# An image loaded by chunks, and fewer warming products: four transfers instead of two for x of image pair 0, and a wait for each chunk

## The chip, the core and the metric

The kernel runs on one core of a Trainium2 chip. The metric is the device time in microseconds (us) of one execution. A core has a matrix engine (TensorE, PE in the profile, with its weight loads as PEld), VectorE (DVE), ScalarE (ACT), GpSimd (POOL) and SyncE (SP). SP, ACT and POOL also issue the transfers (DMAs) between HBM and the on-chip memory SBUF; in the rows their issues stand under SPq, ACTq and POOLq. TensorE writes to PSUM, from where DVE and ACT read. Each engine works through its own instructions in order, and semaphores make one wait for another.

## What is computed

The input x is 4 images of 64 channels and 32 x 32 positions in float32. Two layers follow each other, each with a residual:

```python
x = x + _L0_conv_ref(_ln_c(x), wq, wk, wv, rel_x, rel_y)   # 7x7 windowed attention after a norm over channels
t = _to_tokens(x)
t = t + _L0_ffn_ref(_ln_t(t), ...)                         # 33 data-dependent steps of attention and feed-forward
x = _from_tokens(t, x)
```

The norm over channels is what the change is next to:

```python
def _ln_c(v, eps=1e-06):
    m = jnp.mean(v, axis=1, keepdims=True)
    s = jnp.var(v, axis=1, keepdims=True)
    return (v - m) / jnp.sqrt(s + eps)
```

## The kernel before

**Layout.** Two images share the 128 partitions: channels of one in partitions 0 to 63 (`C` is 64), channels of the other in 64 to 127. The tile `x2` (called `x` in the trace) holds two such pairs, 1024 positions each. The work on positions goes by chunks of 512 columns, j = 0 to 3: chunks 0 and 1 are the first pair ("image 0" in the code, `x2[:, 0]`), 2 and 3 the second. Chunk j covers 16 image rows.

**The start.** SP issues the load of `mean_w`, then the lower half of pair 0 (line 252), two of the four `spread_w` loads, the lower half of pair 1 (line 255), the other two, and then `wv_bd`, masks and one-hot keys. ACT issues `eye`, the upper half of pair 0 (line 812), `wqk`, `wq_nat`, `rel_tab` (lines 813 to 815), and the upper half of pair 1 (line 816); only then does it load its table of functions (line 783). The semaphore `x0_loaded` counts 16 for each of the two halves of pair 0, `t_loaded` 16 for each of the three small tables, `x1_loaded` 16 for each half of pair 1.

**Warming products.** TensorE first multiplies a tile of zeros, `idle_in`, which DVE has set (lines 379 to 381). There are four products of 512 columns. A float32 product appears in the trace as two passes, each with its own weight load, so these are eight passes. Their results are read by nobody.

**The norm.** `centre(j)` (line 346) multiplies chunk j by a matrix that subtracts the mean over channels; the result lies in PSUM. ACT squares it (`square`, line 787), `variance` (line 356) averages the squares on TensorE, ACT takes the root (line 808), DVE the reciprocal (line 1087), and `spread` (line 369) gives it to all channels. DVE's `scale` (line 1104) multiplies it with ACT's copy of the centred chunk.

**TensorE's order** (lines 434 to 456) is written out by hand: centre(0), centre(1), variance of chunk 0, `tables()` (lines 387 and 389, which wait for `t_loaded`), variance of chunk 1, `fold_keys()` (line 396), centre(2) (waits for `x1_loaded`), spread of chunks 0 and 1, centre(3), variance of chunks 2 and 3, then 64 small bias products (lines 425 and 428), queries, and the attention.

Of the kernel before, what the change touches and what calls it, by code (L numbers as in the profile page):

```python
# [29 lines left out]
P = 128  # L30
C = 64
HH, WW = 32, 32
# [29 lines left out]
def build(nc, x, w_qk, w_q, w_v, bias_tables, key_onehot, masks, ident, mean_mat, spread_mat, iotas,  # L62
          attn_mask, ffn_mask, attn_pack, ffn_w1, ffn_pack, out):
    with ExitStack() as ctx:
        def sb(name, shape, dt=F32):
            return ctx.enter_context(nc.sbuf_tensor(name, shape, dt))

        def sem(name):
            return ctx.enter_context(nc.semaphore(name))

        ps = ctx.enter_context(nc.psum_tensor("ps", [P, 8, 512], F32))
# [6 lines left out]
        idle_in = sb("idle_in", [P, 512])  # L78
# [15 lines left out]
        x2 = sb("x2", [P, 2, HH, WW])  # L94
# [49 lines left out]

        next_steps = nc.dram_tensor("next_steps", (NOPS, NB + 1), I32, kind="Internal").ap()

        names = """x0_loaded x1_loaded eye_loaded w_loaded c_loaded m_loaded t_loaded mean_loaded s_loaded zeroed w_zeroed eps_set
            idle_set centre_ready centred centre_copied squared var_ready std_ready normed wk_turned wk_copied tab_ready tab_copied masks_set pads_set k_loaded keys_set q_ready q_copied
            v_ready v_copied bias_ready bias_added v_staged scores_ready
            negmax_ready exp_done rinv_ready probs_ready probs_turned pt_copied v_turned  # L150
# [6 lines left out]
        S = {n: sem(n) for n in names}  # L157

        x_parts = [[x[2 * h + b2] for h in range(2)] for b2 in range(2)]
# [89 lines left out]
        @block.sync  # L249
        def _(sp):  # L250
            sp.dma_start(mean_w[:], mean_mat).then_inc(S["mean_loaded"], 16)
            sp.dma_start(x2[0:C, 0], x_parts[0][0]).then_inc(S["x0_loaded"], 16)
            for r in range(2):
                if r == 1:
                    sp.dma_start(x2[0:C, 1], x_parts[1][0]).then_inc(S["x1_loaded"], 16)
                for odd in range(2):
                    sp.dma_start(spread_w[C * r:C * r + C, odd, :],
                                 spread_mat[C * r:C * r + C, 2 * (2 * r + odd), :]).then_inc(S["s_loaded"], 16)
            sp.wait_ge(S["w_zeroed"], 1)
            for h in range(2):  # L260
                sp.dma_start(wv_bd[C * h:C * h + C, C * h:C * h + C], w_v).then_inc(S["w_loaded"], 16)
            for h in range(2):
                for y in range(2):
                    sp.dma_start(masks_in[C * h + 32 * y:C * h + 32 * y + 32, :],
                                 masks[C * y:C * y + 32, :]).then_inc(S["c_loaded"], 16)
            for h in range(2):
                sp.dma_start(onehot[C * h:C * h + C], key_onehot[:, 0:KR, :]).then_inc(S["k_loaded"], 16)
            sp.wait_ge(S["table_ready"], 1)
            sp.dma_start(next_steps, ahead_i[:]).then_inc(S["table_spilled"], 16)
            sp.wait_ge(S["table_spilled"], 16)  # L270
            sp.dma_start(table[:], next_steps.rearrange("p n -> (p n)").unsqueeze(0)
                         ).then_inc(S["table_loaded"], 16)


            def attention(a, f, ev, row):
                sp.wait_ge(S["fold_d"], a + 1)
                sp.dma_start(wa[:], attn_pack[bass.ds(row, 1)].rearrange("o c k d -> (o c) k d")
                             ).then_inc(S["aw_loaded"], 16)

            def feed_forward(a, f, ev, row):  # L280
                sp.wait_ge(S["ffn_done"], f + 1)
                for h in range(2):
                    sp.dma_start(w1d[C * h:C * h + C, :],
                                 ffn_w1[bass.ds(row, 1)].rearrange("o c k -> (o c) k")
                                 ).then_inc(S["fw_loaded"], 16)
                sp.dma_start(w2p[:], ffn_pack[bass.ds(row, 1)].rearrange("o p k -> (o p) k")
                             ).then_inc(S["fw_loaded"], 16)

            load_next, run, sections = routing(sp)
            load_next()  # L290
            run(attention, feed_forward)

            base = sp.snap(4 * sp.snap(sections()))
            for j in range(4):
                sp.wait_ge(S["summed"], base + j + 1)
                sp.sem_inc(S["passed"], 1)
                for h in range(2):
                    sp.dma_start(o_parts[j // 2][h][:, (j % 2) * 512:(j % 2) * 512 + 512],
                                 osum[C * h:C * h + C, j * 512:j * 512 + 512]).then_inc(S["stored"], 16)
            sp.wait_ge(S["stored"], 16 * 8)  # L300
# [42 lines left out]
        def _(pe):  # L343
            def centre(j, bank=None):

                nc.tensor.matmul(ps[:, j if bank is None else bank, :], centre_w[:], x2f[:, j * 512:j * 512 + 512],  # L346
                                 start=True, stop=True).then_inc(S["centred"], 1)

            def variance(k, j):

                bank, at = VAR_AT[k][j]
                pe.wait_ge(S["squared"], 4 * k + j + 1)
                if k == 0 and j >= 2:
                    pe.wait_ge(S["normed"], j - 1)
                for s in range(4):
                    mm = nc.tensor.matmul(ps[32 * s:32 * s + 32, bank, at:at + P], mean_w[:, P:P + 32],
                                          sq[:, j * 512 + P * s:j * 512 + P * s + P], start=True, stop=True)
                mm.then_inc(S["var_ready"], 1)
# [18 lines left out]
                                     start=True, stop=True)  # L377

            pe.wait_ge(S["idle_set"], 1)
            for i in range(4):  # L380
                nc.tensor.matmul(ps[:, 6, :], idle_in[:, 0:P], idle_in[:], start=True, stop=True)  # L381

            def tables():

# [49 lines left out]
            pe.wait_ge(S["centre_ready"], 1)  # L434
            pe.wait_ge(S["x0_loaded"], 32)
            centre(0)
            centre(1)
            variance(0, 0)
            tables()
# [340 lines left out]
        def _(act):  # L780
# [28 lines left out]
                                     bias=eps_c[:, k:k + 1]).then_inc(S["std_ready"], 1)  # L809

            act.dma_start(eye[:], ident).then_inc(S["eye_loaded"], 16)
            act.dma_start(x2[C:P, 0], x_parts[0][1]).then_inc(S["x0_loaded"], 16)
            act.dma_start(wqk[:], w_qk).then_inc(S["t_loaded"], 16)
            act.dma_start(wq_nat[:], w_q).then_inc(S["t_loaded"], 16)
            act.dma_start(rel_tab[:], bias_tables).then_inc(S["t_loaded"], 16)
# [626 lines left out]
```

## Time and profile before

| | |
|---|---|
| median of 3 runs | 239.64 us (239.6 to 239.88) |
| the profiled execution, its own time | 239.32 us |
| its span, as the profile counts it | 237.2 us |
| TensorE busy | 222.1 us, 94% of the span |
| first product that uses x starts at | 7.08 us |

The span runs from the first to the last recorded instruction; 2.1 us of the execution lie outside it. All times of the trace are counted from the span's start. The profiled execution is 0.32 us shorter than the median of the timed runs. A busy share says how much of the span an engine was at work; the chain of waits, followed back from the last instruction, says which engine's work set the end.

### The profile page before, as it was taken

What the parts mean: (1) busy time and instruction counts of PE and PEld (TensorE: products, weight loads), DVE (VectorE), ACT (ScalarE), POOL (GpSimd) and SP (SyncE); (2) the same over time, 40 slices, a digit from 0 to 9 for tenths busy, and PEclk for the clock granted to TensorE, in tenths of its full rate; (3) what the DMA queues carried; (4) which work ended last, traced back from release to release, by engine and by line L of the source; (5) the groups of instructions that cost most, each with busy time, mean ns of one, the idle gap of its engine ahead of it and who ended that gap; (6) DMA issues with size and microseconds to landing.
All of it is one profiled execution on the core that took longest, in us unless ns stands there. A gap on an engine that the chain in (4) does not pass through costs nothing.

```text
span 237.2 us, 5409 instructions
## 1 busy us (share of the span) xinstructions
PE 222.1 (94%) x1995; PEld 153.4 (65%) x1996; DVE 158.4 (67%) x294; ACT 156.1 (66%) x304; POOL 26.2 (11%) x37
## 2 busy tenths in 40 slices
PE   7999799999899979999999999999999999998991
PEld 3376477666667665422666778887888888885230
DVE  1387456667757754664869999877779778743642
ACT  2573824767687785554589978699777777773641
POOL 9600321212121006200000000000000000000000
PEclk9999999999999999999999999999999999999999
DMA  5600000000000000001000000000000000000016
GB/s 148 146 3 0 3 6 0 3 0 3 19 15 3 1 3 0 0 4 39 7 3 0 1 3 0 3 1 3 0 3 0 3 0 1 3 3 0 0 34 145
DMA packets 3151, 3.60 MB, mean 15 GB/s; under 512 B 1077, under 2 KB 2229, under 8 KB 3126
## 3 DMA queue, kind: packets, MB, share of 16 engines
q1 hardware_dynamic: 2486, 2.59, 4.6%
q10 hardware_dynamic: 544, 0.66, 1.1%
q8 instruction: 16, 0.26, 0.5%
q14 instruction: 9, 0.07, 0.1%
q0 software_dynamic: 96, 0.00, 0.0%
HBM read 2.21 MB, written 1.05 MB: 14 GB/s over the span
## 4 chain that ended last, share of the span: by engine, by line
PE 77%; ACT 10%; DVE 7%; issue 5%; DVEq 0%; ACTq 0%
PE ps L680 12%; PE ps L666 12%; PE ps L645 12%; PE ps L733 6%; PE ps L747 6%; PE ps L507 4%; PE ps L495 4%; PE ps L469 3%; PE ps L381 2%; DVE negmax L1152 2%; ACT prob L862 2%; PE ps L346 2%; PE ps L425 2%; PE ps L369 2%; PE ps L626 2%
## 5 line engine op out<-in xcount | busy, mean ns | idle before, releaser
L999 ACT COPY arena<-ps 128x1024 f32<-128x1024 f32 x32 | 32.3, 1010 | 16.1 <-PE ps L666 15.9
L645 PE MATMUL ps<-h_st,g_st 128*128 128x512 f32 x128 | 38.7, 424 | 0.7 <-ACT late L947 0.4
L1249 DVE TENSOR_REDUCE negmax<-ps 128x1 f32<-128x1024 f32 x32 | 38.4, 1218 | 1.4 <-PE ps L645 1.3
L947 ACT ACTIVATE late<-ps,negmax 128x1024 f32<-128x1024 f32 x32 | 35.8, 1119 | 4.9 <-DVE negmax L1249 4.4
L666 PE MATMUL ps<-eye,late 128*128 128x128 f32 x256 | 33.5, 274 | 0.6 <-DVE late L1259 0.2
L666 PEld LDWEIGHTS ps<-eye,late 128*128 128x128 f32 x256 | 29.1, 140 | 6.9 <-DVE late L1259 2.7
L680 PE MATMUL ps<-arena,late 128*64 128x128 f32 x512 | 31.5, 276 | 1.1 <-ACT arena L999 1.1
L680 PEld LDWEIGHTS ps<-arena,late 128*64 128x64 f32 x512 | 27.6, 137 | 3.8 <-issue 2.2
L862 ACT ACTIVATE prob<-ps,negmax 128x308 f32<-128x308 f32 x32 | 16.3, 514 | 20.9 <-DVE negmax L1152 20.9
L645 PEld LDWEIGHTS ps<-h_st,g_st 128*128 128x128 f32 x128 | 21.8, 188 | 8.9 <-issue 3.2
L1259 DVE TENSOR_SCALAR late<-late,rinv 128x1024 f32<-128x1024 f32 x32 | 24.1, 754 | 1.1
L507 PE MATMUL ps<-prob_t,v_key 103*64 103x128 f32 x192 | 14.0, 281 | 4.5 <-ACT arena L852 1.1
L325 POOL TENSOR_TENSOR v_st<-arena,ones_c 128x308 f32<-128x308 f32 x16 | 11.9, 747 | 55.9 <-PE ps L484 38.0
L1152 DVE TENSOR_REDUCE negmax<-ps 128x2 f32<-128x616 f32 x16 | 12.7, 796 | 6.2 <-PE ps L474 6.2
L1014 ACT ACTIVATE arena<-ps,w2p 128x512 f32<-128x512 f32 x16 | 11.0, 688 | 7.2 <-PE ps L733 7.2
L733 PE MATMUL ps<-h,w1d 64*128 64x512 f32 x64 | 15.5, 614 | 0.0
L1161 DVE TENSOR_SCALAR prob<-prob,rinv 128x308 f32<-128x308 f32 x32 | 15.0, 509 | 0.6
L507 PEld LDWEIGHTS ps<-prob_t,v_key 103*64 103x64 f32 x192 | 10.2, 136 | 7.8 <-ACT arena L852 1.7
L747 PE MATMUL ps<-arena,w2p 128*64 128x512 f32 x64 | 15.1, 602 | 0.0
L873 ACT COPY prob_t<-ps 103x384 f32<-103x384 f32 x32 | 13.7, 483 | 1.6 <-PE ps L495 1.4
L495 PE MATMUL ps<-eye,prob 128*103 128x128 f32 x96 | 14.4, 287 | 0.2 <-DVE prob L1161 0.2
L1256 DVE RECIPROCAL rinv<-rowsum 128x1 f32<-128x1 f32 x32 | 5.2, 161 | 13.1 <-ACT late L947 12.2
(125 smaller groups left out, 314.8 us busy)
## 6 DMA issues: line engine op xcount, KB each, us to landing
out<-osum SPq DMA_DIRECT2D x8, 128.0 KB, 2.4
x<-in_x SPq DMA_DIRECT2D x2, 256.0 KB, 5.2
x<-in_x ACTq DMA_DIRECT2D x2, 256.0 KB, 5.8
onehot<-in_key_onehot SPq DMA_DIRECT2D x2, 133.0 KB, 2.8
w1d<-in_ffn_w SPq DMA_DIRECT2D x4, 64.0 KB, 2.2
w2p<-in_ffn_pack SPq DMA_DIRECT2D x2, 65.5 KB, 1.9
spread_w<-in_spread_mat SPq DMA_DIRECT2D x4, 32.0 KB, 5.5
mean_w<-in_mean_mat SPq DMA_DIRECT2D x1, 96.0 KB, 2.3
```

The lines of the kernel that those rows point to most:

```text
L495: mm = nc.tensor.transpose(ps[0:CH, 4 + h, c * P:c * P + P], prob[:, pp, h, c * CH:c * CH + CH], eye[:])
L507: mm = nc.tensor.matmul(ps[C * h:C * h + C, 7, 0:P], v_key[0:CH, pp, c, C * h:C * h + C], prob_t[0:CH, pp, h, c, :], start=(c == 0), stop= ...
L645: mm = nc.tensor.matmul(ps[:, 2 * h + c, :], g_st[:, b2, h, q0:q0 + P], h_st[:, b2, h, part, c * 512:c * 512 + 512], start=(part == 0), st ...
L666: mm = nc.tensor.transpose(ps[:, bank + i, (c % 4) * P:(c % 4) * P + P], pr[:, n % 2, c * P:c * P + P], eye[:])
L680: mm = nc.tensor.matmul(ps[C * h:C * h + C, 7, cols], vk[:, g // 2, c, C * h:C * h + C], prt[:, g % 2, h, c, cols], start=(c == 0), stop=( ...
L733: mm = nc.tensor.matmul(ps[:, set0 + 2 * h + c, :], w1d[C * h:C * h + C, c * P:c * P + P], h2[C * h:C * h + C, t * 512:t * 512 + 512], sta ...
L747: mm = nc.tensor.matmul(ps[C * h:C * h + C, set0 + bank, :], w2p[:, c * C:c * C + C], hid[t % 2][:, 2 * h + c, :], start=(i == 0), stop=(i ...
L862: ins = nc.scalar.activation(prob[:, pp, h, 0:NKEY], ps[:, 2 * pp + h, 0:NKEY], ACT.Exp, bias=negmax[:, pp, h:h + 1], accum_out=rowsum[:, ...
L947: nc.scalar.activation(pr[:, n % 2, :], ps[:, 2 * (n % 2):2 * (n % 2) + 2, :], ACT.Exp, bias=negmax[:, 0, n % 2:n % 2 + 1], accum_out=rows ...
L999: nc.scalar.copy(prt[:, n // 8 % 2, n % 2, :, q0:q0 + P], ps[:, bank:bank + 2, :].rearrange("p b (c q) -> p (b c) q", c=4)).then_inc(S["s_ ...
L1249: nc.vector.tensor_reduce(negmax[:, 0, n % 2:n % 2 + 1], ps[:, 2 * (n % 2):2 * (n % 2) + 2, :], mybir.AxisListType.XY, ALU.max, negate=Tru ...
L1259: nc.vector.tensor_scalar(pr[:, n % 2, :], pr[:, n % 2, :], rinv[:, 0, n % 2:n % 2 + 1], None, ALU.mult).then_inc(S["s_prob"], 1)
```

## The change

The two transfers of pair 0 become four. SP and ACT each load rows 0 to 15 of their half (chunk 0) with `x0_loaded`, and rows 16 to 31 (chunk 1) with a new semaphore, `xb_loaded`. TensorE waits for `x0_loaded` ahead of centre(0) as before, and newly for `xb_loaded` ahead of centre(1). The warming products go from four of 512 columns to two of 512 and one of 256.

```diff
@@ block.sync
-            sp.dma_start(x2[0:C, 0], x_parts[0][0]).then_inc(S["x0_loaded"], 16)
+            sp.dma_start(x2[0:C, 0, 0:16], x_parts[0][0][:, 0:16]).then_inc(S["x0_loaded"], 16)
+            sp.dma_start(x2[0:C, 0, 16:HH], x_parts[0][0][:, 16:HH]).then_inc(S["xb_loaded"], 16)
@@ block.tensor
-            for i in range(4):
-                nc.tensor.matmul(ps[:, 6, :], idle_in[:, 0:P], idle_in[:], start=True, stop=True)
+            for n in (512, 512, 256):
+                nc.tensor.matmul(ps[:, 6, 0:n], idle_in[:, 0:P], idle_in[:, 0:n], start=True, stop=True)
@@ block.tensor
             pe.wait_ge(S["centre_ready"], 1)
             pe.wait_ge(S["x0_loaded"], 32)
             centre(0)
+            pe.wait_ge(S["xb_loaded"], 32)
             centre(1)
@@ block.scalar
-            act.dma_start(x2[C:P, 0], x_parts[0][1]).then_inc(S["x0_loaded"], 16)
+            act.dma_start(x2[C:P, 0, 0:16], x_parts[0][1][:, 0:16]).then_inc(S["x0_loaded"], 16)
+            act.dma_start(x2[C:P, 0, 16:HH], x_parts[0][1][:, 16:HH]).then_inc(S["xb_loaded"], 16)
```

On ACT's queue at the start of the program, before (names in brackets are the semaphores waited for):

```order
L811 DMA eye<-in_ident 128x128
L812 DMA x<-in_x 64x1024
L813 DMA wqk<-in_w_qk 64x128
L814 DMA wq_nat<-in_w_q 64x64
L815 DMA rel_tab<-in_bias_tables 64x98
L816 DMA x<-in_x 64x1024
L783 ACT_TABLE_LOAD
```

and now (line numbers have moved by up to 3):

```order
L813 DMA eye<-in_ident 128x128
L814 DMA x<-in_x 64x512
L815 DMA x<-in_x 64x512
L816 DMA wqk<-in_w_qk 64x128
L817 DMA wq_nat<-in_w_q 64x64
L818 DMA rel_tab<-in_bias_tables 64x98
L819 DMA x<-in_x 64x1024
L785 ACT_TABLE_LOAD
```

The loads of `wqk`, `wq_nat`, `rel_tab` and pair 1, and the table load, now stand behind one more issue. On SP the loads of `spread_w` and pair 1 do likewise.

On TensorE at the start, before:

```order
2 L381 MATMUL ps<-idle_in 128x512 [waits idle_set]
3 L381 MATMUL ps<-idle_in 128x512 x3
4 L346 MATMUL ps<-x,centre_w 128x512 [waits x0_loaded,centre_ready]
5 L346 MATMUL ps<-x,centre_w 128x512
6 L356 MATMUL ps<-sq,mean_w 32x128 [waits squared]
7 L356 MATMUL ps<-sq,mean_w 32x128 x3
8 L387 MATMUL ps<-eye,wqk 64x64 [waits eye_loaded,t_loaded]
```

and now:

```order
2 L382 MATMUL ps<-idle_in 128x512 [waits idle_set]
3 L382 MATMUL ps<-idle_in 128x512
4 L382 MATMUL ps<-idle_in 128x256
5 L347 MATMUL ps<-x,centre_w 128x512 [waits x0_loaded,centre_ready]
6 L347 MATMUL ps<-x,centre_w 128x512 [waits xb_loaded]
7 L357 MATMUL ps<-sq,mean_w 32x128 [waits squared]
8 L357 MATMUL ps<-sq,mean_w 32x128 x3
9 L388 MATMUL ps<-eye,wqk 64x64 [waits eye_loaded,t_loaded]
```

The second centring product has a wait of its own; nothing behind it has moved.

## Rows read from the trace of the kernel before

**Rows 1.** The page: busy us (share) and instructions, granted clock, chain by engine.

```profile
PE 222.1 (94%) x1995; PEld 153.4 (65%) x1996; DVE 158.4 (67%) x294; ACT 156.1 (66%) x304; POOL 26.2 (11%) x37
...
PEclk9999999999999999999999999999999999999999
...
PE 77%; ACT 10%; DVE 7%; issue 5%; DVEq 0%; ACTq 0%
```

**Rows 2.** The chain of waits in order of time: start us, us, what.

```profile
1.44 5.63 PE ps L381 x8
7.07 0.01 issue
7.08 1.96 PE ps L346 x4
9.03 0.36 PE ps L356 x8
9.39 0.17 PE ps L387
...
10.49 1.05 PE ps L346 x2
```

**Rows 3.** Timeline of weight loads: start us, us, engine line op [idle before].

```profile
2.46 0.33 PEld L381 LDWEIGHTS ps<-idle_in 128*128 128x128 f32 x1 [0.52 <-issue]
...
5.02 0.33 PEld L381 LDWEIGHTS ps<-idle_in 128*128 128x128 f32 x1 [0.52 <-issue]
...
5.62 0.19 PEld L381 LDWEIGHTS ps<-idle_in 128*128 128x128 f32 x1 [0.27 <-issue]
...
6.05 0.19 PEld L381 LDWEIGHTS ps<-idle_in 128*128 128x128 f32 x1 [0.24 <-issue]
...
7.05 0.30 PEld L346 LDWEIGHTS ps<-x,centre_w 128*128 128x128 f32 x2 [0.81 <-issue]
...
8.01 0.19 PEld L346 LDWEIGHTS ps<-x,centre_w 128*128 128x128 f32 x1 [0.24 <-issue]
```

**Rows 4.** Timeline of the queues of ACT and SP, and of ACT, same columns.

```profile
1.19 0.56 ACTq L812 DMA_DIRECT2D x<-in_x  x1
...
1.78 0.87 ACTq L813 DMA_DIRECT2D wqk<-in_w_qk  x1
...
3.34 0.62 ACTq L815 DMA_DIRECT2D rel_tab<-in_bias_tables  x1
...
3.71 1.24 SPq L257 DMA_DIRECT2D spread_w<-in_spread_mat  x2
3.99 0.62 ACTq L816 DMA_DIRECT2D x<-in_x  x1
...
4.64 1.28 ACT L783 ACT_TABLE_LOAD   x1 [4.51 <-issue]
...
8.21 0.60 ACT L787 ACTIVATE sq<-ps 128x512 f32<-128x512 f32 x1 [2.08 <-PE ps L346]
```

**Rows 5.** DMA issues: KB each, median us from issue to landing.

```profile
x<-in_x SPq DMA_DIRECT2D x2, 256.0 KB, 5.2
x<-in_x ACTq DMA_DIRECT2D x2, 256.0 KB, 5.8
onehot<-in_key_onehot SPq DMA_DIRECT2D x2, 133.0 KB, 2.8
...
spread_w<-in_spread_mat SPq DMA_DIRECT2D x4, 32.0 KB, 5.5
...
rel_tab<-in_bias_tables ACTq DMA_DIRECT2D x1, 24.5 KB, 5.7
```

**Rows 6.** Stretches: PE, PEld, DVE, ACT, POOL busy, clock, DMA share, GB/s.

```profile
2.00:4.00 2.00, 2.00 (x3) 0.66 (x2) 0.29 (x1) 0.00 (x0) 2.00 (x4) 1.00 0.56 131
4.00:6.00 2.00, 2.00 (x4) 0.85 (x3) 0.00 (x0) 1.35 (x2) 2.00 (x2) 1.00 1.04 299
6.00:8.00 2.00, 1.99 (x5) 0.68 (x4) 0.00 (x0) 0.13 (x1) 2.00 (x2) 1.00 1.04 216
```

More of the change, by code:

```diff
@@ L145, in build @@
         next_steps = nc.dram_tensor("next_steps", (NOPS, NB + 1), I32, kind="Internal").ap()
-        names = """x0_loaded x1_loaded eye_loaded w_loaded c_loaded m_loaded t_loaded mean_loaded s_loaded zeroed w_zeroed eps_set
+        names = """x0_loaded xb_loaded x1_loaded eye_loaded w_loaded c_loaded m_loaded t_loaded mean_loaded s_loaded zeroed w_zeroed eps_set
             idle_set centre_ready centred centre_copied squared var_ready std_ready normed wk_turned wk_copied tab_ready tab_copied masks_set pads_set k_loaded keys_set q_ready q_copied
```

## The prediction

> **What bounds the kernel now.** I read the page first. TensorE is busy for 94% of the span and carries 77% of the chain of waits [rows 1], so a change in the first microseconds counts only if it brings TensorE's later work forward: 228 of the 237 us lie behind the tables at 9.3 us and hold no changed instruction. The chain in order of time shows what sets the start [rows 2]: eight warming passes from 1.44, then at 7.08 the four passes of centre(0) and centre(1), the first variance at 9.03, the tables at 9.39 (the chain's figure; the instruction itself starts at 9.32, where its predecessors still drain), and so on to centre(2) at 10.49, with almost no gap. The row to see there is the "issue" of 0.01 us at 7.07: TensorE seems never to wait for x. The weight loads tell more [rows 3]. A warming pass starts its successor's load every 0.86 us up to 5.02, after 0.60 us at 5.62, and then after 0.43 at 6.05. These are the two levels of TensorE's clock, 1.2 and 2.4 GHz: the granted clock of rows 1 and 6 is full throughout, but the passes show the lower level until about 5.4 (of the 0.60 us from 5.02, 0.34 at the lower level and 0.26 at the upper make up one pass), with the engine at work without a break since 1.44. By this beat the last pass starts at 6.48 and its columns are in by 6.91, while the weights of centre(0) are loaded at 7.05. So TensorE waited 0.14 us for something, and the upper half of pair 0 landed at 1.19 + 5.8 = 6.99 [rows 4, 5]. Warming and loading end within 0.1 us of each other, and both have to be shortened for centre(0) to start earlier. The change does both.
>
> **Part 1, fewer warming products.** Before: 8 passes, columns in at 6.91. Now four full passes, which as before end at 5.02, and two half passes, which are the columns of one full pass: 5.02 to 5.62 [rows 3]. TensorE is free at 5.62, a removal of 1.29 us. What hid this work until now was the wait for x.
>
> **Part 2, chunk 0 lands alone.** Each of the four transfers has 128 KB. A transfer of that size on quiet queues took 2.8 us (133 KB) [rows 5], which from an issue at 1.19 would be 4.0; the other bound is the old landing, 6.99. The DMA engines are at 0.56 of their time from 2 to 4 us and full from then on [rows 6], so neither bound is excluded; I take their middle, 5.5, less 0.1 for the quiet start: 5.4. With 0.06 us from landing to weight load (6.99 to 7.05), centre(0) starts at the later of 5.62 and 5.46, so at 5.6, against 7.05; bounds 5.6 and 7.05.
>
> **Part 3, chunk 1 lands.** The bytes ahead of it are those ahead of the old landing, its issue is one issue (0.56 us [rows 4]) later. Bounds 6.99 and 7.55; I take 7.1, since the DMA engines are full then (share 1.04 [rows 6]) and bytes, not issues, set the pace. The new wait holds TensorE with variance(0), the tables and all else queued behind. centre(1) starts at 7.05 to 7.61, where before it started at 8.01 [rows 3]. Its two passes take 0.86, the variance 0.36, so TensorE would reach the tables at 8.3 to 8.85 instead of 9.32. ACT is not in the way: its table load moves from 4.64 to 5.20 and with the 0.2 us activation behind it is done by 6.7, when centre(0) ends (5.6 + 1.1); its first square starts at 6.8 instead of 8.21 [rows 4] and is over before centre(1) is.
>
> **Part 4, what is late next.** The tables wait for `rel_tab`, which was issued at 3.34 and landed 5.7 later, at 9.04 [rows 4, 5]; before, this came 0.28 us ahead of need. It can't come earlier, and it stands behind the added issue. If it lands where it did, the tables start at 9.04 + 0.06 = 9.10, a gain of 0.22 us and the cap of this change in this execution. If its landing moves with its issue, by 0.56, they start at 9.66, a loss of 0.34; if the issue behind the added one takes 0.87 rather than 0.56, as that of `wqk` did, a loss of 0.65. Between these, the DMA share is 1.04 from 4 to 8 us with the same bytes to move, which speaks for the first; that every transfer on this queue took 5.7 or 5.8 us from its issue [rows 5] speaks for the second. I take 9.2, near the first: tables at 9.26, a gain of 0.06. The page "DMA: Bandwidth & Descriptors" of the Trainium skill, section "Queues, rings and completion order", says that a semaphore's increment lands only after every earlier write of that DMA engine, whichever queue it came from. By that rule the landing of `rel_tab` follows the bytes and not the issue, and the tables would start at 9.10. No row of the trace shows the rule itself.
>
> The next waits behind are covered if only just: the upper half of pair 1 landed at 3.99 + 5.8 = 9.79 and would land by 10.35 at the latest, against centre(2)'s 10.42 (10.49 in the chain [rows 2]); the last `spread_w`, issued at about 3.71 + 0.62 = 4.33, landed by 9.8 and would by 10.4 [rows 4, 5], and is wanted only behind centre(2), at 11.5 [rows 2]. From the tables on TensorE is in one piece up to the biases, so the end moves by what the tables move.
>
> **Sum.** Against the profiled execution: 239.32 - 0.06 = 239.26, with bounds -0.22 and +0.65. The timed median is 0.32 us above the profiled execution. If that difference has nothing to do with the start, the median becomes 239.58. But one thing in the start can differ between executions: the moment when the clock rises. Each warming pass on the lower level costs 0.43 us more, and in the kernel before there are eight ahead of centre(0), so a rise that comes 0.6 us later costs 0.3. The new kernel's warming, which starts at 2.46 - 0.85 = 1.61 by its beat, ends by 1.61 + 5 x 0.855 = 5.9 wherever the clock rises, and the wait for `rel_tab` at 9.1 absorbs slow passes before it. I count half of the 0.32 as of this kind: 239.58 - 0.16 = 239.42, so **239.4 us**, a change of -0.1%.
>
> **Rivals.**
> *The clock rises late in most timed runs (faster).* Then the old kernel pays in full and the new one does not. At the most, all eight old passes go at the lower level and end at 1.61 + 6.84 = 8.45 instead of 6.91, 1.5 us later. With the whole 0.32 as such a delay and `rel_tab` at its old landing, the new median is 239.64 - 0.32 - 0.22 = 239.1; where the old kernel's other runs are slower than these three, the gain is larger still. For it: all three timed runs are slower than the profiled one, by 0.28 to 0.56. Against: three runs within 0.28 us of each other. The Trainium skill's page "TensorE: Matmul & The Clock Gate", Part 1, says that the moment of the change varies from run to run by about half a microsecond; one trace can't show this.
>
> *The small tables land late (on the slower side).* Place: `tables()` on TensorE. Price: landing shift less 0.22, at most 0.65. It decides from a shift of 0.22 us on, and exceeds what can be told from no change from 0.7 us on. For it the even 5.7 us of every row of ACT's queue. Time: 239.58 + 0.06 + 0.34 = 239.98 without a clock effect. The skill's page on DMA, section "Rules for kernel authors", advises one large transfer instead of several small ones; here that costs an issue on each of two queues.
>
> *The clock stays down (slower).* TensorE is free at 5.62, 0.25 us behind the rise at about 5.4, and then has work in pieces: 0.86 at 5.6, a gap to 7.1, 0.86, a gap from 8.3 to 9.1. Where the rise would have come later than 5.6, a gap comes ahead of it, and the rise may come later yet. It decides from where the lower level lasts beyond 8 us: each pass there costs 0.43, and the work from 9.1 to centre(2) would double, some 1.5 us in all: 241.
>
> *The change doesn't do what it says.* Chunk 0 lands hardly ahead of chunk 1, since two queues and the transfers behind share the same engines. Then centre(0) starts near 6.9 and centre(1) at 7.8, the tables wait all the same for `rel_tab`, and the time is that of the forecast within 0.1.
>
> **Chances.** Forecast, with tables between 9.1 and 9.5: 0.50. Late rise, 239.1 or less: 0.22. Tables late, 239.98: 0.15. Clock stays down: 0.05. Hardly split: 0.08. About 0.2% (0.48 us) is what a measurement can tell from no change. Faster by more than that needs 239.16 or less: most of the late rise and a little of the forecast's lower part, 0.27. Slower by more needs 240.12 or more: a part of the late tables and the clock that stays down, 0.11. The rest, 0.62, is within. The range leaves out the far late rise and the two slow tails: 239.0 to 239.95.
>
> **What would show it.** Right: centre(0)'s weight load near 5.7, centre(1)'s product near 7.1, a first square near 6.8, a gap of TensorE of over 0.5 us ahead of the tables (line 388), which then start 0.05 to 0.1 us behind the landing of `rel_tab`, between 9.1 and 9.5. Passes of 0.43 us for centre(0). Wrong: the tables start at 8.8 or before (then `rel_tab` does not bound, or lands earlier); or they start on time and the end moves by another amount, which would mean that the end is not tied to them; or passes of 0.86 us in centre(1).

## The result

The changed kernel takes 238.56 us (median of 20 runs) against 239.57 us of the kernel before (20 runs); the ratio is 0.997, with a 95% interval of 0.9955 to 0.9984. A second measurement on another occasion gave 238.70 against 239.73, ratio 0.9953 (0.9941 to 0.9965). The forecast was 239.4, with a range of 239.0 to 239.95. By the medians the kernel is faster by 1.0 us, by the ratio's interval by 0.4 to 1.1 us, and the time lies below the range.

The profiled execution took 238.53 us, its span is 236.4 us; before, 239.32 and 237.2. This is the chain of waits of the changed kernel in order of time (start us, us, what), which answers to [rows 2]:

```profile
3.98 4.55 DMA rel_tab<-in_bias_tables
8.54 0.04 issue
8.58 0.24 PE ps L388
8.82 0.32 PE ps L390 x4
...
9.76 1.05 PE ps L347 x2
```

The chain no longer comes through the warming and centring products. It comes from the queue of ACT, over the transfer of `rel_tab`, to the tables, which start at 8.58 where they started at 9.39 in the chain and 9.32 by the instruction. centre(2) follows at 9.76 instead of 10.49. TensorE's weight loads and products with what they waited for in the brackets [rows 3]:

```profile
4.17 0.32 PEld L382 LDWEIGHTS ps<-idle_in 128*128 128x128 f32 x1 [0.52 <-issue]
...
4.73 0.19 PEld L382 LDWEIGHTS ps<-idle_in 128*128 128x128 f32 x1 [0.24 <-issue]
...
5.72 0.30 PEld L347 LDWEIGHTS ps<-x,centre_w 128*128 128x128 f32 x2 [0.81 <-issue]
5.75 2.01 PE L347 MATMUL ps<-x,centre_w 128*128 128x512 f32 x4 [0.43 <-DMA x<-in_x]
...
6.64 0.30 PEld L347 LDWEIGHTS ps<-x,centre_w 128*128 128x128 f32 x2 [0.62 <-DMA x<-in_x]
6.89 0.60 ACT L789 ACTIVATE sq<-ps 128x512 f32<-128x512 f32 x1
...
8.58 0.24 PE L388 MATMUL ps<-eye,wqk 64*64 64x64 f32 x1 [0.46 <-DMA rel_tab<-in_bias_tables]
```

centre(0) at 5.75, centre(1) at 6.64 by its weights, the first square at 6.89, and the wait of 0.46 us ahead of the tables: the picture of the prediction, but shifted. And these are its DMA issues (KB each, median us from issue to landing), beside [rows 5]:

```profile
x<-in_x SPq DMA_DIRECT2D x2, 128.0 KB, 4.2
x<-in_x ACTq DMA_DIRECT2D x2, 128.0 KB, 4.1
x<-in_x SPq DMA_DIRECT2D x1, 256.0 KB, 4.6
x<-in_x ACTq DMA_DIRECT2D x1, 256.0 KB, 4.7
...
spread_w<-in_spread_mat SPq DMA_DIRECT2D x4, 32.0 KB, 4.5
...
rel_tab<-in_bias_tables ACTq DMA_DIRECT2D x1, 24.5 KB, 4.6
```

`rel_tab` was issued 0.64 us later than before (3.98 for 3.34; the forecast counted 0.56), but landed 4.6 us from its issue and not 5.7: at 8.54 and not at 9.04.

### The profile page after: what moved, and what is told of

Read it like the earlier page. It is cut to its first block, busy times and chain, and to the rows that moved or that the text cites. A ratio compares the mean times of both kernels' runs of the same rounds, so it can differ in the third digit from the quotient of the medians.

```text
span 236.4 us, 5407 instructions
## 1 busy us (share of the span) xinstructions
PE 220.4 (93%) x1993; PEld 152.8 (65%) x1994; DVE 158.4 (67%) x294; ACT 156.2 (66%) x304; POOL 26.2 (11%) x37
## 4 chain that ended last, share of the span: by engine, by line
PE 74%; ACT 10%; DVE 7%; issue 5%; DMA 2%; ACTq 1%; DVEq 0%
PE ps L682 12%; PE ps L668 12%; PE ps L647 12%; PE ps L735 6%; PE ps L749 6%; PE ps L509 4%; PE ps L497 4%; PE ps L471 3%; DVE negmax L1155 2%; ACT prob L865 2%; PE ps L426 2%; DMA rel_tab<-in_bias_tables 2%; PE ps L370 2%; PE ps L628 2%; PE ps L486 1%
```

## The first four experiments: each part alone, and both kernels again

All times are medians; "before" in this series is 239.73 us (29 runs). The ratio is that of the run to this "before", with its 95% interval in brackets.

**The kernel before, again.**

> The kernel before, once more, for a second trace of it. In the first trace rel_tab landed at 9.04 us and the tables started at 9.32; in the changed kernel they landed at 8.54 and started at 8.58. Theory A (the split itself makes the small loads land earlier): rel_tab lands at 9.0 within 0.15 again. Theory B (landings differ between executions by half a microsecond, whatever the kernel): it may land anywhere from 8.4 to 9.1, and the clock's rise too may come elsewhere than at 5.4. Time 239.0 to 239.9.

239.60 us, ratio 0.9995 (0.9979 to 1.0012). The weight loads of its trace:

```profile
5.02 0.34 PEld L381 LDWEIGHTS ps<-idle_in 128*128 128x128 f32 x1 [0.52 <-issue]
5.87 0.34 PEld L381 LDWEIGHTS ps<-idle_in 128*128 128x128 f32 x1 [0.52 <-issue]
6.72 0.34 PEld L381 LDWEIGHTS ps<-idle_in 128*128 128x128 f32 x1 [0.52 <-issue]
7.51 0.44 PEld L346 LDWEIGHTS ps<-x,centre_w 128*128 128x128 f32 x2 [0.45 <-issue]
```

and its chain:

```profile
1.44 6.48 PE ps L381 x8
7.92 1.72 PE ps L346 x4
9.64 0.36 PE ps L356 x8
10.00 0.17 PE ps L387
```

Here the passes keep the beat of 0.85 us up to 6.72, where in the first trace they were at 0.43 from 5.62 on. The clock rose at about 7 us instead of 5.4, after the same unbroken work since 1.44. Warming ended at 7.92 instead of 7.07 in the chain, and the tables started 0.61 us later. The span is 237.8, 0.6 more. `rel_tab` landed 6.1 us from its issue, at 9.4, later than either theory allowed: landings do scatter by some tenths of a microsecond.

**The changed kernel, again.**

> The changed kernel, once more, for a second trace. Theory A: rel_tab lands at 8.5 within 0.15, the tables start 0.05 behind it. Theory B: it lands elsewhere, up to 9.1, and the tables follow it. Under both the tables start right behind the landing. Time 238.1 to 239.0, with a run near 240.3 among them if the clock can stay down.

238.70 us, ratio 0.9953 (0.9941 to 0.9965). Its trace, too, has a late rise, and its chain reads:

```profile
1.44 4.64 PE ps L382 x6
6.08 2.42 PE ps L347 x4
8.51 0.35 PE ps L357 x8
8.86 0.17 PE ps L388
```

Warming is five full passes' worth of columns. It cost 4.64 us here against 3.88 in the first trace (from 1.44 to the 0.43 us wait that ends at 5.75), and centre(0) ran on the lower level: the rise came at about 7.4 us, against about 4.4. Still the tables start at 8.86, only 0.28 later. The kernel before lost 0.61 between its two traces, where the rise moved from about 5.4 to about 7. `rel_tab` landed after 4.7 us, at 8.7, and the chain no longer comes through it.

**Only the split.**

> Four transfers and both waits, but the four warming products of 512 columns as before. If the gain needs both parts: TensorE is busy with warming until 6.5 to 6.9, centre(0) starts there instead of 5.7, centre(1) right behind, tables at 8.6 to 9.0; 238.7 to 239.2. If the early landing of rel_tab (theory A) is all: within 0.3 of the changed kernel. If the gain is in the warming alone: 239.5.

```diff
-            for n in (512, 512, 256):
-                nc.tensor.matmul(ps[:, 6, 0:n], idle_in[:, 0:P], idle_in[:, 0:n], start=True, stop=True)
+            for i in range(4):
+                nc.tensor.matmul(ps[:, 6, :], idle_in[:, 0:P], idle_in[:], start=True, stop=True)
```

239.59 us, ratio 0.9988 (0.9973 to 1.0004). The time is the one that was expected if the gain were in the warming alone (239.5), but the next run rules that out. `rel_tab` landed at 3.98 + 4.9 = 8.9, but the rise was late and the warming in the way:

```profile
1.44 6.42 PE ps L382 x8
7.87 1.72 PE ps L347 x4
```

**Only the shorter warming** (the same lines of the change, with x of pair 0 in two transfers).

> The shorter warming alone, x of pair 0 in two transfers. Theory A: centre(0) still waits for x at 6.99, nothing is gained where the clock had risen early: 239.4 within 0.3. Theory B with a late rise as the cause: 0.3 to 0.6 faster than before, 239.0. If short warming is what lets the clock stay down in some runs, one in ten of these is near 241 as well.

239.62 us, ratio 1.0009 (0.9989 to 1.0030). Its chain:

```profile
1.18 5.81 DMA x<-in_x
7.00 0.14 issue
7.13 1.95 PE ps L346 x4
```

TensorE waits for x from the end of the warming to 7.1 us, and the tables stand at 9.44. Five of its 12 runs took 240.56 to 241.2 us, so its interval is wide.

So neither part does anything that can be measured, and both together give 1.0 us. Warming and the wait for x end at nearly the same time; each part removes one of them and leaves the other.

## The next four: what the split does, and what the warming does

"Before" in this series is 239.67 us (30 runs).

**All four transfers are waited for ahead of centre(0).**

> The changed kernel, but centre(0) waits for all four transfers of pair 0. If the gain is the faster landing alone: rel_tab lands 4.6 to 4.9 us from its issue (8.6 to 8.9), pair 0 is complete at 6.6, centre(0) starts at 6.65, the tables at about 8.85, 0.1 to 0.3 later than in the changed kernel: 238.8 median. If centring chunk 0 early carries the gain: 1.0 us later, 239.4 to 239.6. If gaps keep the clock down: more runs near 240.3 than the 2 in 26 of the changed kernel, since the gap from 5.6 to 6.65 is in one piece.

```diff
             pe.wait_ge(S["x0_loaded"], 32)
+            pe.wait_ge(S["xb_loaded"], 32)
             centre(0)
-            pe.wait_ge(S["xb_loaded"], 32)
             centre(1)
```

238.98 us, ratio 0.9976 (0.9948 to 1.0004). By the medians it keeps 0.7 us of the 1.0, so centring chunk 0 ahead of chunk 1 would be worth about 0.3; but its interval overlaps those of the changed kernel and reaches no gain at all. In its trace the last transfer of pair 0 landed at 6.9, the products started at 7.05 and the tables at 9.36, which is no better than before; `rel_tab` took 5.1 us. Its 12 runs go from 238.4 to 241.1, so this one trace is a poor measure of the kernel.

**Split by channels instead of by chunks.** Four transfers again, of 32 partitions and rows of 4 KB, and centre(0) waits for all of them.

> Pair 0 in four transfers again, but by channels: 32 partitions and 4 KB rows each, and centre(0) waits for all. Theory size (rows of 4 KB on the DMA queues hold up what stands behind them, rows of 2 KB do not): rel_tab lands 5.6 to 6.1 us from its issue as before, at 9.6 to 10.0, and the tables start there; 239.9 or more. Theory number (more and smaller transfers let the queues' bytes flow earlier): 4.6 to 4.9 as in the changed kernel, 238.8.

```diff
-            sp.dma_start(x2[0:C, 0, 0:16], x_parts[0][0][:, 0:16]).then_inc(S["x0_loaded"], 16)
-            sp.dma_start(x2[0:C, 0, 16:HH], x_parts[0][0][:, 16:HH]).then_inc(S["xb_loaded"], 16)
+            sp.dma_start(x2[0:32, 0], x_parts[0][0][0:32]).then_inc(S["x0_loaded"], 16)
+            sp.dma_start(x2[32:C, 0], x_parts[0][0][32:C]).then_inc(S["xb_loaded"], 16)
...
             pe.wait_ge(S["x0_loaded"], 32)
+            pe.wait_ge(S["xb_loaded"], 32)
             centre(0)
-            pe.wait_ge(S["xb_loaded"], 32)
```

ACT's two transfers are cut in the same way. 237.95 us (7 runs), ratio 0.9919 (0.9890 to 0.9948). Its median is 0.6 to 0.75 us below those of the changed kernel (238.56, 238.70), though nothing is centred ahead of the rest. `rel_tab` landed 4.2 us from its issue, at 7.8, earlier than under either theory. Length of rows as the cause falls: rows of 4 KB did not hold up anything.

**The variance of chunk 1 ahead of the tables.**

> The changed kernel with the variance of chunk 1 ahead of the tables on TensorE. In the changed kernel's trace TensorE waits 0.46 us for rel_tab while the squares of chunk 1 are ready at 8.40. If the tables bound through rel_tab: 0.1 to 0.3 us faster where the clock rises early, nothing where it rises late; 238.4. If fold_keys, which needs ACT's copy of the tables' first product, is then late: a gap of up to 0.3 behind the tables and no gain, 238.6 to 238.8.

```diff
             variance(0, 0)
+            variance(0, 1)
             tables()
-            variance(0, 1)
```

238.77 us, ratio 0.9950 (0.9926 to 0.9975): as the changed kernel. In its trace `rel_tab` landed at 9.0, 5.0 us from its issue, and the chain shows why the filled gap brought nothing:

```profile
8.57 0.43 PE ps L357 x8
9.00 0.04 issue
9.04 0.24 PE ps L388
9.29 0.32 PE ps L390 x4
9.60 0.04 issue
9.64 0.33 PE ps L397 x4
```

TensorE comes out of the second variance at 9.0 and goes straight into the tables; that variance itself waited for its square. fold_keys starts at 9.64, hardly behind the 0.56 us of the tables, so it was not late either. Whether the swap pays where `rel_tab` lands at 8.5 can't be told from this trace.

**One warming product.**

> The changed kernel with one warming product of 512 columns instead of two and a half; it ends at 3.3 us, and TensorE then sits idle until chunk 0 lands at about 5.6. If the warming products matter through the clock: nearly all runs have the lower level through centre(0) and centre(1), which then end at 8.3 or later, and many have it beyond 9 us, at 240.3 or more; median 239 to 240.5. If the products are only a cost: as the changed kernel, 238.6.

The warming loop is cut to one product of 512 columns. 239.95 us, ratio 1.0016 (0.9991 to 1.0041): all of the gain is gone. The chain:

```profile
1.19 4.20 DMA x<-in_x
5.39 0.14 issue
5.52 3.75 PE ps L347 x4
9.27 0.59 PE ps L357 x8
9.86 0.24 PE ps L388
```

Two of its weight loads, one pass apart:

```profile
6.51 0.34 PEld L347 LDWEIGHTS ps<-x,centre_w 128*128 128x128 f32 x1 [0.52 <-DMA x<-in_x]
7.36 0.34 PEld L347 LDWEIGHTS ps<-x,centre_w 128*128 128x128 f32 x1 [0.52 <-issue]
```

Chunk 0 was there at 5.39, 0.2 earlier than in the traces of the changed kernel, but the four centring passes took 3.75 us instead of 2.0. TensorE had sat idle for the 2.0 us before them, and these passes have the beat of the lower level, 0.85 us. The warming products are no mere cost.

## The last four: how far the split goes

"Before" in this series is 239.66 us (28 runs).

**By channels, again.**

> The kernel of part_split once more, for its time (237.95 from 7 runs) and a second trace. If the split by channels really lands earlier than the split by chunks: all of pair 0 by 5.9 us and rel_tab by 8.0 again; 237.9 to 238.3. If the first trace was a favourable execution: pair 0 by 6.6, rel_tab at 8.5 to 8.9, 238.6.

238.16 us (11 runs), ratio 0.9951 (0.9933 to 0.9968). The median is again below those of the changed kernel, by 0.4 to 0.5 us, but the ratio is that of the changed kernel's second measurement (0.9953): how much this cut gains over the split by chunks isn't settled. Landings repeat the first trace:

```profile
x<-in_x SPq DMA_DIRECT2D x2, 128.0 KB, 3.2
x<-in_x ACTq DMA_DIRECT2D x2, 128.0 KB, 3.5
...
rel_tab<-in_bias_tables ACTq DMA_DIRECT2D x1, 24.5 KB, 4.2
```

and the chain comes through the warming, neither through x nor through `rel_tab`:

```profile
1.45 4.56 PE ps L382 x6
6.01 1.72 PE ps L347 x4
```

The last of pair 0 landed at 1.7 + 3.9 = 5.6 (in the changed kernel at 1.8 + 4.8 = 6.6; before at 7.0). Each issue of a 32-partition transfer takes 0.42 to 0.44 us instead of 0.56, and `rel_tab` is issued at 3.6 and lands at 7.8, ahead of need. The stretches (PE, PEld, DVE, ACT, POOL busy, clock, DMA share, GB/s) of this kernel, for comparison with [rows 6]:

```profile
2.00:4.00 2.00, 2.00 (x3) 0.67 (x2) 0.29 (x1) 0.00 (x0) 2.00 (x4) 1.00 1.04 288
4.00:6.00 2.00, 2.00 (x5) 1.02 (x4) 0.00 (x0) 1.08 (x1) 2.00 (x2) 1.00 1.01 238
```

and of the changed kernel:

```profile
2.00:4.00 2.00, 2.00 (x3) 0.68 (x2) 0.29 (x1) 0.00 (x0) 2.00 (x4) 1.00 0.82 182
4.00:6.00 2.00, 1.57 (x5) 0.79 (x4) 0.00 (x0) 0.72 (x1) 2.00 (x2) 1.00 0.95 260
```

The same stretch of two runs that do half of the change each, only the shorter warming and then only the split:

```profile
2.00:4.00 2.00, 2.00 (x3) 0.67 (x2) 0.29 (x1) 0.00 (x0) 2.00 (x4) 1.00 0.64 183
2.00:4.00 2.00, 2.00 (x3) 0.67 (x2) 0.29 (x1) 0.00 (x0) 2.00 (x4) 1.00 0.46 138
```

From 2 to 4 us the kernel before moved 131 GB/s at a share of 0.56 (141 in its second trace), the changed one 182 (175), the split by channels 288 at full share. It is tempting to read the step from 131 to 182 as the work of the split by chunks, but the two runs above speak against that: the uncut transfers with the shorter warming moved 183, and the split by chunks with the old warming 138. Over all traces the uncut transfers and those by chunks can't be told apart here (131, 141, 173, 183 against 138 and 175 to 206), and among them the rate goes with the length of the warming, for a reason that no run shows. Only the split by channels stands out: 299, 288, 305, and 291 with the old warming. The DMA engines were not full in that stretch before, and transfers of 32 partitions fill it.

**By channels, with the four old warming products.**

> Pair 0 in four transfers by channels, with the four warming products of before. If warming is what hides the earlier landing: TensorE leaves the warming at 6.9 to 8.0, depending on the clock's rise, and the tables start at 8.7 to 9.9: 239.2 to 239.6, as split_only. If the earlier landing pays by itself: 238.5.

239.64 us, ratio 0.9996 (0.9978 to 1.0013). Pair 0 was there by 5.6 again, and centre(0) started only when the warming let it. Even a much earlier x, with `rel_tab` at 7.8, is worth nothing measurable under the old warming.

**Both pairs by channels.**

> Short warming, and both pairs in four transfers by channels. If more transfers of half the size speed up all that is queued, pair 1 lands at 8.3 instead of 8.9, which nobody waits for, and the time is that of part_again within 0.2. If the added issues delay ACT's table load (4.9 to 5.5, done at 7.0) the first square is 0.1 to 0.3 late and the time with it.

238.19 us (6 runs), ratio 0.9939 (0.9919 to 0.9959): as pair 0 alone (238.16 in this series). Its trace has the earliest tables of all, at 7.96, 0.12 ahead of those of part_again.

**Two transfers, and a small one behind each.**

> Pair 0 in two transfers as before, short warming, and on each of the two queues one extra transfer of 4 KB (64 rows of 64 bytes, read by nobody) where the changed kernel has its added issue. If a later issue alone shortens what stands behind: rel_tab lands 4.6 to 5.0 us from its issue, at 8.6 to 9.0, as in the changed kernel. If the split of the large transfer is what counts: 5.6 to 6.1 from its issue, at 9.5 to 10.0, and the tables start there. x itself lands at 6.9 to 7.0 under both; 239.3 under the first, 239.9 under the second.

```diff
             sp.dma_start(x2[0:C, 0], x_parts[0][0]).then_inc(S["x0_loaded"], 16)
+            sp.dma_start(dummy[0:C], ident[0:C, 0:16]).then_inc(S["d_loaded"], 16)
```

and the like on ACT, with the upper half (`dummy` is the tile called `filler`), under the shorter warming. 239.37 us, ratio 0.9987 (0.9970 to 1.0004). `rel_tab` took 5.2 us from its issue at 3.98 and landed at 9.2. In the other three traces with uncut transfers it landed at 8.9, 9.0 and 9.4, in the six with the split by chunks at 8.5, 8.7, 8.7, 8.9, 9.0 and 9.1, in the four with the split by channels at 7.8 three times and once at 7.7. The 5.2 us lie between the two expectations. In this one trace a later issue alone shortened the time from issue to landing, by 0.4 to 0.9 us; it did not bring the landing forward.

## Why the prediction was wrong

**What held.** The end is tied to the start of the tables. Span less the chain's start of the tables is 227.81 us before and 227.82 after, and between 227.7 and 228.0 in all other traces, though the tables start anywhere from 7.96 to 10.00:

| kernel | tables (chain) | span | difference |
|---|---|---|---|
| before, first and second trace | 9.39, 10.00 | 237.2, 237.8 | 227.8, 227.8 |
| changed, first and second trace | 8.58, 8.86 | 236.4, 236.6 | 227.8, 227.7 |
| only the split | 9.94 | 237.7 | 227.8 |
| only the shorter warming | 9.44 | 237.4 | 228.0 |
| by channels, second trace | 8.08 | 235.9 | 227.8 |

That warming and x end within 0.14 us of each other and both must be shortened was right: either part alone gave 0.9988 and 1.0009. The warming ended at 1.44 + 3.88 = 5.32, not 5.62, since the clock rose at about 4.4 in this execution (the pass from 4.17 took 0.56). centre(0) at 5.75 against "5.6", the first square at 6.89 against 6.8, the tables 0.04 us behind the landing of `rel_tab`: all near what was worked out. Part of this is luck: the forecast had centre(0) wait for the end of the warming at 5.62, and it waited 0.43 us for x instead, which landed at 5.58.

**The step that failed is Part 4**: "It can't come earlier, and it stands behind the added issue." The tables started at 8.58, not 9.26, so the gain in this pair of traces is 0.74 by the instruction and not 0.06; the prediction's own sign of being wrong was a start at 8.8 or before. I took the old landing, 9.04, as a floor, because the bytes ahead of `rel_tab` are the same and its issue is later. In both traces of the changed kernel it landed below that, at 8.5 and 8.7. These two flatter it: over the six traces with the split by chunks `rel_tab` landed at 8.8 on average (8.5 to 9.1), over the four uncut ones at 9.1 to 9.2 (8.9 to 9.4), and the two groups overlap. That it lands earlier by chunks is likely, but not shown as firmly as for the split by channels (7.7 to 7.8 in four traces). The bytes ahead of it would set a floor if the DMA engines had been full from the start. [Rows 6] showed that they were not: 0.56 and 131 GB/s from 2 to 4 us. I used this row to bound the landing of chunk 0, and not to ask what smaller transfers would do to everything behind. The split by channels moved 288 GB/s there, which over 2 us is 0.31 MB more, above the 256 KB of one large transfer of x; there the earlier bytes and the earlier landings go together. For the split by chunks the rate explains nothing, as shown above, and why its landings come earlier stays open. The same error sits in Part 3: chunk 1 was complete at 6.6, below its floor of 6.99. What spoke for the other bound, "every transfer on this queue took 5.7 or 5.8 us", was misread as well: `wq_nat` took 5.5 and `eye`, the first on the queue, 2.5.

**The second term that was too small is the clock.** I counted 0.16 us for it. The rise came at about 5.4 in one trace of the kernel before and at about 7 in the other, which cost 0.61 us; the changed kernel, with rises at about 4.4 and 7.4, lost 0.28. The rival "rises late in most timed runs" named the mechanism and said 239.1 or less. With late rises in both kernels the tables stand at 10.00 and 8.86, 1.14 apart; with early ones at 9.39 and 8.58, 0.81 apart. The measured 1.0 us lies between the two. The timed runs have no trace, but as an estimate their times less 229.9 us (227.8 and the 2.1 outside the span) give the start of the tables: 8.9 to 10.0 in the 20 runs before, with the median at 9.7, and a median of 8.7 in the 20 of the changed kernel. So the typical run before is later than the profiled one (9.39), and of the forecast's miss of 0.84 us some 0.6 is the start of the new tables (8.7 for 9.26); most of the rest is the half of the 0.32 us that I had counted as having nothing to do with the start.

**Part 2** took 5.4 for chunk 0; the last half landed at 1.18 + 4.4 = 5.6, and TensorE waited 0.43 us for it. The early centring that this allows is worth 0.3 to 0.4 us by the medians (238.98 without it, 238.56 and 238.70 with it); by the ratios, 0.9976 against 0.9970 and 0.9953, it isn't shown.

**The rivals on the slower side** did not decide the median. In neither trace of the changed kernel were the tables later than before. "The clock stays down" was seen in a trace only where the gap is large: with one warming product the centring passes took nearly twice as long (3.75 us for 2.0) and the gain was gone. It may have come in single timed runs: two of the 20 of the changed kernel took 240.27 and 240.34 us at a mean granted clock of 0.991, where the others have 0.994 to 1.000. The kernel before has such runs too (240.6 to 241.4 us at 0.991), and none of them has a trace. The Trainium skill's page "DMA: Bandwidth & Descriptors", section "Rules for kernel authors", advises one transfer over 128 partitions, since two to disjoint halves share the same engines and serialize. Here cutting 64 partitions into twice 32 brought the last byte of pair 0 from 7.0 to 5.6 us. The measurement decides, for transfers of this size at the start of a kernel. What the prediction drew from the rule on semaphore increments in the same page of the Trainium skill, section "Queues, rings and completion order", 9.10 for the tables, is not borne out by 8.58; no run here tests the rule itself.

**What stays open.** Why 128 KB transfers of 32 partitions fill the DMA engines from 2 to 4 us, and neither 256 KB nor 128 KB over 64 partitions does. Length of rows is excluded as the cause (4 KB rows were the fastest); against the mere delay by one more issue stands one trace. Of the 0.7 us and more by which `rel_tab` landed earlier under the split by channels than in the changed kernel, its earlier issue (3.6 for 3.98) makes up 0.4; the rest was not taken apart. Open, too, is why the rate from 2 to 4 us goes with the length of the warming.

## What to carry to other kernels

Where a transfer's bytes look like a floor for all that is queued behind it, look at the DMA share in the stretch before: if the engines are not full, the floor is not one, and cutting the first large transfer can bring later ones forward; which way it is cut matters, here by channels more than by chunks. When two things that the same engine waits for end within a tenth or two of a microsecond of each other, shorten both at once, since either alone measures as nothing. Compare more than one pair of traces before a difference between them is called an effect: 131 against 182 GB/s looked like one until the runs of each part alone were laid beside it. The lowest medians here (237.95, 238.16 and, with both pairs cut, 238.19 us) belong not to the finest pipeline but to the simplest cut: 32 partitions per transfer, one wait for all, and a warming that ends within 0.3 us of the landing of x. In these kernels the warming sets the start of the tables again; one of a length between one product and two and a half was not tried with them.

## What the runs showed of the hardware

- The rise from 1.2 to 2.4 GHz came at about 4.4, 5.4, 7.0 and 7.4 us in executions that had all been at work since 1.44. The profile's granted clock is 1.00 in all of them in that stretch; only the beat of the passes (0.85 against 0.43 us) tells.
- Issuing a transfer of 32 partitions of x took 0.41 to 0.42 us on SP and 0.44 to 0.45 on ACT, most of 64 partitions 0.56 to 0.63.
- The third issue on ACT's queue took 0.87 us in both kernels, whether it loaded `wqk` or the second part of x. With 32 partitions per transfer of x it took 0.44, and the fifth, of `wq_nat`, took 0.85 instead of 0.62.
